# Layer 3: the spread maximum row added by VectorE instead of TensorE

## The diff under test

In layer 3 of both batches TensorE's B tile ends with the scores. A new step "spread" after "top" makes, once a batch, one 128 x 1024 tile in which each row holds the negated maxima, and ScalarE copies it to SBUF as MB (max_on_all_rows). VectorE then adds MB to each B tile while moving it from PSUM to a probs buffer, and ScalarE takes the exponential there in place. The PSUM tile is free after VectorE's addition. Layer 1 keeps its maximum pass. ORDER is new throughout.

```diff
--- before.py
+++ after.py
@@ -76,6 +76,7 @@
 
 
 LAST = (3, 1)
+SHIFTED = ((3, 0), (3, 1))
 
 
 def groups(L, b):
@@ -91,16 +92,16 @@
 
 
 ORDER = (
-    "NNVAAAAANANAAVATAAAABABABABAABPTBABPABABAPBAPABPAB"
...
-    "PEPPPPPPEPPPP"
+    "NNVAAAAANANAVAAATAAABABABABABAAPTABABAPABBPBABABPT"
...
+    "PPPPPPEPPPEPPPP"
 )
 
 
@@ -139,6 +140,8 @@
         if L in (0, 2) or g == 0:
             steps["A"] += [("A", L, b, g, t) for t in range(8)]
             steps["T"] += [("top", L, b, g)]
+            if (L, b) in SHIFTED:
+                steps["T"] += [("spread", L, b)]
         steps["B"] += [("B", L, b, g, t) for t in TILES[(L, b, g)]]
         if (L, b) == LAST:
             steps["P"] += [("PV1", L, b, g, t, 0) for t in range(8)] + [("oh", L, b, g)] + [
@@ -163,6 +166,10 @@
 
     def last_reader(s):
         kind, L = s[0], s[1]
+        if kind == "B" and s[1:3] in SHIFTED:
+            return "dve"
+        if kind == "spread":
+            return "act"
         if kind in ("A", "norm", "den", "bcast", "q", "k") or (kind, L) in (("v", 0), ("y", 2)):
             return "dve"
         if kind in ("B", "top", "fold") or (kind, L) in (("v", 1), ("v", 2), ("v", 3), ("y", 0)):
@@ -181,6 +188,8 @@
         return {s: n for n, s in enumerate([s for s in plan if s[0] in kinds and s[1] in layers])}
 
     b_no = number(("B",))
+    shift_no = {s: n for n, s in enumerate([s for s in b_no if s[1:3] in SHIFTED])}
+    spread_no = number(("spread",))
     b_order = list(b_no)
     half_no = number(("q", "k"))
     full_no = {s: n for n, s in enumerate([s for s in half_no if s[:2] != ("k", 2)])}
@@ -268,7 +277,7 @@
         RH = sb("recips_hi", [128, 128], F32R)
         RT = sb("recip_rows", [128, 128], F32R)
         lob = {(L, k): sb(f"lo_bias{L}_{k}", [128, 1]) for L in SPLIT for k in "kq"}
-        pick = sb("max_picker", [128, 128], F32R)
+        pick = sb("max_picker", [128, 2, C], F32R)
         w3vo = sb("w3vo", [C, C])
         b3eff = sb("b3eff", [C, 1])
         gb0 = sb("gamma_bo", [C, 1])
@@ -281,7 +290,8 @@
         eps = sb("eps", [C, 2])
         xsum = sb("x_sums", [C, B])
 
-        zeros = sb("zeros", [128, NKV])
+        MB = sb("max_on_all_rows", [128, N])
+        zeros = MB[:, 0:NKV]
 
         ps = ctx.enter_context(nc.psum_tensor("products", [128, RING, N], F32))
         acc = ctx.enter_context(nc.psum_tensor("attn_acc", [128, N], F32))
@@ -302,6 +312,7 @@
         max_folded = sem("max_folded")
         maxrows_in = [sem(f"maxrows_in{b}") for b in range(B)]
         pv_done = sem("pv_done")
+        shifted_exp = sem("shifted_exp")
         den_acc = sem("den_acc")
         acc_out = sem("acc_out")
         half_out = sem("half_out")
@@ -380,10 +391,27 @@
         norm_no = number(("norm",))
         halves = (slice(0, HALF), slice(HALF, N))
 
+        def wait_probs(eng, s):
+
+            if s in shift_no:
+                eng.wait_ge(shifted_exp, shift_no[s] + 1)
+            else:
+                wait_read(eng, s)
+
+        def wait_probs_free(eng, s):
+
+            n = b_no[s]
+            if n >= NP:
+                p = b_order[n - NP]
+                eng.wait_ge(pv_done, pv_done_at[p])
+                q = ("PV1", *p[1:4], max(p[4], 1), 0)
+                if q in den_no:
+                    eng.wait_ge(den_acc, den_no[q])
+
         def sum_exps(engine, eng, s):
 
             n = b_no[("B", *s[1:5])]
-            wait_read(eng, ("B", *s[1:5]))
+            wait_probs(eng, ("B", *s[1:5]))
             if s[4] == 1:
                 wait_sum_free(eng, s)
                 first_in = P[:, (n - 1) % NP, :]
@@ -440,13 +468,13 @@
             for b in range(B):
                 nc.gpsimd.memset(V2[b][:, :, :, :, :], 0.0).then_inc(cleared, 1)
                 nc.gpsimd.memset(MR[b][:, :].bitcast(F32), 0.0).then_inc(cleared, 1)
-            nc.gpsimd.memset(pick[:, :].bitcast(F32), 0.0).then_inc(cleared, 1)
+            nc.gpsimd.memset(pick[:, :, :].bitcast(F32), 0.0).then_inc(cleared, 1)
             pool.wait_ge(cleared, 9)
             for b in range(B):
                 nc.gpsimd.memset(V2[b][:, :, :, :, D2:D2 + 1], 1.0).then_inc(cleared, 1)
             for a in range(2):
                 pool.wait_ge(cleared, 11 + a)
-                nc.gpsimd.memset(pick[WIDE * a:WIDE * a + 1, :].bitcast(F32), 1.0).then_inc(cleared, 1)
+                nc.gpsimd.memset(pick[WIDE * a:WIDE * a + 1, a, :].bitcast(F32), 1.0).then_inc(cleared, 1)
             for s in plan:
                 if s in den_no and s[4] < POOL_SUM:
                     sum_exps(nc.gpsimd, pool, s)
@@ -529,14 +557,19 @@
                                          ACT.Identity).then_inc(read_act, 1)
                 elif kind == "B":
                     n = b_no[s]
+                    if s in shift_no:
+                        wait_read(act, s)
+                        nc.scalar.activation(P[:, n % NP, :], P[:, n % NP, :], ACT.Exp,
+                                             scale=SCALE[L]).then_inc(shifted_exp, 1)
+                        continue
                     wait_tile(act, s)
-                    if n >= NP:
-                        p = b_order[n - NP]
-                        act.wait_ge(pv_done, pv_done_at[p])
-                        q = ("PV1", *p[1:4], max(p[4], 1), 0)
-                        if q in den_no:
-                            act.wait_ge(den_acc, den_no[q])
+                    wait_probs_free(act, s)
                     nc.scalar.activation(P[:, n % NP, :], slot(s), ACT.Exp, scale=SCALE[L]).then_inc(read_act, 1)
+                elif kind == "spread":
+                    wait_tile(act, s)
+                    if spread_no[s]:
+                        wait_read(act, [q for q in shift_no if plan.index(q) < plan.index(s)][-1])
+                    nc.scalar.activation(MB[:, :], slot(s), ACT.Identity).then_inc(read_act, 1)
                 elif kind == "oh":
                     u = s[1:]
                     act.wait_ge(pv_done, half_pv)
@@ -590,7 +623,7 @@
                 ins.then_inc(dve_chain, 1)
                 dve.wait_ge(dve_chain, links[0])
 
-            nc.vector.memset(zeros[:, :], 0.0).then_inc(zeroed, 1)
+            nc.vector.memset(zeros, 0.0).then_inc(zeroed, 1)
             nc.vector.memset(eps[:, 0:1], EPS)
             link(nc.vector.memset(eps[:, 1:2], 16 * EPS))
             dve.wait_ge(w1_in, 16)
@@ -676,6 +709,12 @@
                         m4 = m[:, 0:16].rearrange("p (m n a) -> p m n a", m=4, n=2)
                         nc.vector.tensor_tensor(ZT[:, u % 2, :].rearrange("p (a m) -> p m a", a=2), m4[:, :, 0, :],
                                                 m4[:, :, 1, :], ALU.min).then_inc(max_folded, 1)
+                elif s in shift_no:
+                    n = b_no[s]
+                    wait_tile(dve, s)
+                    wait_read(dve, ("spread", L, b))
+                    wait_probs_free(dve, s)
+                    nc.vector.tensor_tensor(P[:, n % NP, :], slot(s), MB[:, :], ALU.add).then_inc(read_dve, 1)
                 elif kind == "den":
                     wait_tile(dve, s)
                     p = previous("bcast", s)
@@ -808,14 +847,14 @@
 
             pe.wait_ge(zeroed, 1)
             for i in range(WARMUP):
-                nc.tensor.matmul(slot(jobs[0])[:, 0:NKV], zeros[:, 0:128], zeros[:, :], start=True, stop=True)
+                nc.tensor.matmul(slot(jobs[0])[:, 0:NKV], zeros[:, 0:128], zeros, start=True, stop=True)
             for s in plan:
                 kind, L, b = s[0], s[1], s[2] if len(s) > 2 else None
                 if kind == "warm":
                     following = next(p for p in plan[plan.index(s):] if p in job)
                     if job[following] >= RING:
                         wait_read(pe, jobs[job[following] - RING])
-                    nc.tensor.matmul(slot(following)[:, 0:NKV], zeros[:, 0:128], zeros[:, :], start=True, stop=True)
+                    nc.tensor.matmul(slot(following)[:, 0:NKV], zeros[:, 0:128], zeros, start=True, stop=True)
                     continue
                 if kind == "ya":
                     s = ("y", L, b)
@@ -930,15 +969,21 @@
                                                   (FA, FB)[g][b][rows, halves[half]], start=True, stop=True)
                     else:
                         for h in halves:
-                            nc.tensor.matmul(slot(s)[:, h], FB[b][:, 128 * t:128 * (t + 1)], FA[b][:, h],
-                                             start=True, stop=False)
-                    if L in (1, 3):
+                            mm = nc.tensor.matmul(slot(s)[:, h], FB[b][:, 128 * t:128 * (t + 1)], FA[b][:, h],
+                                                  start=True, stop=s in shift_no)
+                    if L in (1, 3) and s not in shift_no:
                         if t == 0:
                             pe.wait_ge(cleared, 13)
                             pe.wait_ge(maxrows_in[b], max_count(L, b, g))
                         for i, h in enumerate(halves):
```

(24 more changed lines are left out.)

## The computation

```python
xn = group_norm(x)                       # 32 groups, then gn_w, gn_b
q, k, v = split(einsum('bchw,oc->bohw', xn, qkv_w) + qkv_b)   # each as [b, 1024, 128]
sim = einsum('bic,bjc->bij', q, k) * 128 ** -0.5
attn = softmax(sim, axis=-1)
out = einsum('bij,bjc->bic', attn, v)
out = einsum('bchw,oc->bohw', from_seq(out), out_w) + out_b
return out + x
```

## The kernel as it stood

| | |
|---|---|
| median of 3 runs | 370.57 us (369.66 to 370.78) |
| profiled execution | 369.77 us, its span 367.6 us |
| TensorE (PE) busy | 339.6 us (92%) |
| VectorE (DVE) busy | 246.5 us (67%) |
| ScalarE (ACT) busy | 192.3 us (52%) |
| GpSimd (POOL) busy | 52.0 us (14%) |
| the chain that ended last | PE 74%, DVE 17%, ACT 4%, issue 4% |

### Its profile

One profiled execution on the slowest core, in us unless ns is written; L12 is line 12 of the kernel. 1 busy time (PEld: TensorE's weight loads), 2 busy tenths in 40 slices (PEclk: granted clock), 3 DMA queues, 4 the chain that ended last, 5 costly groups with the idle time before them and its releaser, 6 DMA issues.

```text
span 367.6 us, 4597 instructions
## 1 busy us (share of the span) xinstructions
PE 339.6 (92%) x1766; PEld 147.7 (40%) x1766; DVE 246.5 (67%) x325; ACT 192.3 (52%) x235; POOL 52.0 (14%) x37
## 2 busy tenths in 40 slices
PE   8888989899899996899999999979999999999995
PEld 5343223333434442344343445534443343643441
DVE  2889796778889857498867437986981153890543
ACT  4454678877673477736556535237147725214310
POOL 5000000000006600000000425003210021005700
PEclk9885899999999999899999999999999999999999
DMA  7000000000000000000000000000000000000101
GB/s 295 30 0 2 0 3 1 0 2 0 2 0 2 0 0 2 2 2 2 0 4 0 2 0 0 2 0 1 3 2 4 0 0 2 0 0 2 57 0 57
DMA packets 1436, 4.43 MB, mean 12 GB/s; under 512 B 168, under 2 KB 520, under 8 KB 1288
## 3 DMA queue, kind: packets, MB, share of 16 engines
q1 hardware_dynamic: 1416, 4.15, 3.0%
HBM read 2.99 MB, written 1.05 MB: 11 GB/s over the span
## 4 chain that ended last, share of the span: by engine, by line
PE 74%; DVE 17%; ACT 4%; issue 4%; DVEq 0%; ACTq 0%
PE attn_acc L966 13%; PE attn_acc L960 11%; DVE neg_max L666 7%; PE products L933 7%; PE products L929 6%; PE products L918 5%; PE products L845 4%; PE products L879 4%; PE products L849 4%; PE products L857 3%; PE products L892 3%; PE products L941 2%; PE products L1015 2%; DVE neg_max L669 2%; ACT probs L539 2%
## 5 line engine op out<-in xcount | busy, mean ns | idle before, releaser
L539 ACT ACTIVATE probs<-products 128x1024 f32<-128x1024 f32 x128 | 126.9, 1025 | 86.2 <-PE products L941 50.1
L666 DVE TENSOR_REDUCE neg_max<-products 128x2 f32<-128x1024 f32 x64 | 75.9, 1219 | 14.8 <-PE products L879 14.4
L966 PE MATMUL attn_acc<-probs,v 128*128 128x512 f32 x128 | 64.0, 614 | 0.1
L960 PE MATMUL attn_acc<-probs,v 128*32 128x512 f32 x384 | 50.3, 612 | 0.1
L393 POOL TENSOR_TENSOR prob_sum<-prob_sum,probs 128x1024 f32<-128x1024 f32 x16 | 37.7, 2358 | 66.4 <-ACT probs L539 65.8
L669 DVE TENSOR_REDUCE neg_max<-products 128x1 f32<-128x1024 f32 x32 | 37.8, 1219 | 8.6 <-PE products L884 6.6
L393 POOL TENSOR_TENSOR prob_sum<-probs 128x1024 f32<-128x1024 f32 x4 | 9.4, 2360 | 229.9 <-ACT probs L539 229.9
L663 DVE TENSOR_REDUCE neg_max<-products 128x4 f32<-128x1024 f32 x32 | 37.7, 1219 | 4.1 <-PE products L892 3.6
L933 PE MATMUL products<-rows_a,rows_b 128*128 128x512 f32 x64 | 31.3, 611 | 0.5 <-ACT v L518 0.3
L966 PEld LDWEIGHTS attn_acc<-probs,v 128*128 128x128 f32 x128 | 21.8, 189 | 20.9 <-issue 17.1
L684 DVE RECIPROCAL recips<-products 128x128 f32<-128x128 f32 x10 | 9.6, 956 | 21.7 <-PE products L986 21.6
(11 more groups left out here) (140 smaller groups left out, 388.1 us busy)
## 6 DMA issues: line engine op xcount, KB each, us to landing
w<-w_rest SPq DMA_DIRECT2D x1, 1236.5 KB, 7.6
x<-x SPq DMA_DIRECT2D x2, 512.0 KB, 4.6
tmp<-row_selector SPq DMA_DIRECT2D x1, 512.0 KB, 8.4
y<-x SPq DMA_DIRECT2D x1, 512.0 KB, 2.6
y<-x SPq DMA_DIRECT2D x2, 256.0 KB, 2.0
w<-w_first SPq DMA_DIRECT2D x1, 147.0 KB, 2.2
rounded_a<-max_rows SPq DMA_DIRECT2D x8, 4.0 KB
max_half_rows<-max_rows SPq DMA_DIRECT2D x4, 4.0 KB
```

What stands on the lines that cost most here:

```text
L539: nc.scalar.activation(P[:, n % NP, :], slot(s), ACT.Exp, scale=SCALE[L]).then_inc(read_act, 1)
L666: nc.vector.tensor_reduce(out=m[:, 2 * t:2 * t + 2], in_=slot(s).rearrange("p (a n) -> p a n", a=2), op=ALU.max, axis=AX.X, negate=True).t ...
L960: mm = nc.tensor.matmul(acc[32 * j:32 * j + 32, h], lhs, P[:, b_no[q] % NP, halves[a]], start=t0 == 0 if L == 0 else t0 % 2 == 0, stop=t0 ...
L966: mm = nc.tensor.matmul(acc[:, h], V13[b][:, t0, :], P[:, b_no[q] % NP, h], start=t0 == first, stop=t0 == last)
```

## Timing with the edit

The kernel needs nearly the same time, 0.35% less.

The changed kernel took 368.91 us (median of 14 runs, 367.64 to 369.32) against 369.70 us for the kernel before in the same series: a ratio of 0.9965 with an interval of 0.9951 to 0.9979. By this ratio it is 1.3 us faster (the two medians differ by 0.8 us), about a third of the 4.1 us that the prediction summed up. The profiled execution took 369.29 us, its span was 367.2 us.

A forecast was written before the change was run, and what follows sets the result against it. TensorE was taken as the bound: 6.9 us of passes less 1.4 us of spreads leaves 5.5 us, counted as 2.7 us in batch 1 and 1.4 us in batch 0, 4.1 us in all: 366.5 us, range 362.0 to 371.0 us.

The forecast's parts named there:

- a gain of 1.4 us was booked for batch 0: Batch 0's layer 3: two or three additions fill VectorE beside layer 2's maxima, so only about half the batch's gain counts, 1.4 us.
- 2.7 us were won, as booked: Batch 1's layer 3: additions hidden behind 1.92 us of scores a tile, so nearly all of its 2.7 us is gained.
- the longer way from score to probability: Layer 3: it delays only the first product; in the tail many products of earlier tiles stand before the last one.
- 19.49 of 20 us busy as TensorE's limit: Where batch 0's layer 3 overlaps layer 2: TensorE, busy over 19 of 20 us at full clock, bounds the kernel.
- The forecast's rival: Batch 0: in-order additions hold up layer 2's maxima; 9.8 us in full less 5.5 saved, about 375 us; slower 0.15.
- two parts of that sum: Layer 3: each pass lost saves 0.43 us, 6.9 us over sixteen tiles; two spread steps cost about 1.4 us at most.
- the forecast 1.22 us: Layer 3 on VectorE: each of sixteen additions takes 1.22 us beside a busy GpSimd, 19.5 us in all.
- its bound of 0.73: Spread step on TensorE: a pair of rounded 128-row matmuls takes at most 0.73 us.

## Review

### Why the prediction was wrong: the order had a price, and the longer way needed it

The direction was right; the size was not: 1.3 us instead of 4.1 us.

**The main cause.** The change is two changes, and neither pays by itself. The additions in the old order made the kernel 2.40% slower, the new order with all maximum passes (the matmuls that add the row of maxima to a score tile) on TensorE 1.59% slower, both together 0.35% faster:

| | old order | new order |
|---|---|---|
| passes on TensorE | 1 | 1.0159 (1.0131 to 1.0186) |
| additions on VectorE | 1.0240 (1.0203 to 1.0276) | 0.9965 (0.9951 to 0.9979) |

Within the new order the additions are worth 1.94 points, about 7.2 us of 370; the new order takes 5.9 us of that back. (Counted the other way, the additions cost 8.9 us in the old order and the new order wins 10.2 us back.) The forecast priced the additions and took the order for free. That is the step that failed: no term of its sum stood for the new ORDER, though every engine follows it from the first step.

The traces of the kernel before and of the changed one, with spans of 367.6 and 367.2 us, show where the forecast was missed. Up to batch 0's layer 2 result 1.5 us were lost, where nothing was booked. From there to batch 1's layer 2 result 1.7 us were lost, and from that to the transpose of batch 1's row maxima in layer 3 0.9 us were won, where a gain of 1.4 us was booked for batch 0. Behind that transpose 2.7 us were won, as booked.

**Why the additions need the new order.** The prediction said that the longer way from score to probability delays only the first product. In the old order it does not: a product follows its tile's scores after few other steps. The clearest case is the kernel with additions in batch 0 alone and the old order again from batch 1's layer 2 result on. Behind that result it lost 1.6 us (66.6 instead of 65.0 us) with four passes fewer, at a granted clock of 1.00: TensorE waited 3.1 us in two waits for exponentials that come behind an addition.

With all additions in the old order TensorE waited 5.5 us in three such waits, and 2.7 us in two for the row of the spread step. The granted clock from 240 to 270 us was 0.81 to 0.85 instead of 1.00, and two tiles took over 3 us. Its first fall came behind a wait of 2.14 us for that row, which belongs to where the step was put and not to the old order as such; so a part of the 2.40%, not measured by itself, is the price of that place. A wait alone does not explain the fall of the clock: in the changed kernel a wait of 2.48 us at the same place left it at 1.00. From batch 1's layer 2 result to the end, where the clock was 1.00 and only 0.6 us of that wait fell, the old order with additions still took 64.8 us, against 65.0 before and 61.4 in the new order. The new order puts more scores ahead of the products; from batch 0's layer 2 result to the end its waits for exponentials are 0.8 us.

**The early steps.** The new order already differs in layer 0, where no addition exists. The old order with only its first 285 steps replaced took 370.87 us, 1.0022 of the kernel before, and the changed kernel with those steps put back took 367.66 us, 0.9936. About 1 us of the missing gain lies there. TensorE's mean clock from 30 to 60 us was 0.71 to 0.79 in four traces with the new steps and 0.81 to 0.86 in five with the old ones.

**Batch 0: TensorE does not bound there.** The prediction read 19.49 of 20 us busy as TensorE's limit and booked a gain of 1.4 us. But from batch 0's layer 2 result to batch 1's the time rose from 90.3 to 92.0 us. Around 246 us the chain runs through the group statistics, the normalised x and layer 2's projections, and TensorE waits 1.93 us there in the kernel before and 2.48 us in the changed one; busy shares over 20 us hide that.

```profile
244.29 0.36 PE L1024 MATMUL products<-mean_var,w 128*128 128x4 f32 x2 [1.93 <-DVE mean_var L762]
```

```profile
246.23 0.35 PE L1069 MATMUL products<-mean_var,w 128*128 128x4 f32 x2 [2.48 <-DVE mean_var L801]
```

The forecast's rival, that the additions on VectorE hold up that work, is not the reason either, taken alone: with the passes of batch 0's first four tiles back on TensorE, and so no addition left in that stretch, it took 92.2 us. Nor is the spread step: the new order without it, and with all passes on TensorE, took 94.4 us there, of which some 1.3 us are two tiles at a low clock. With the old order and passes the stretch took 90.3 us in three kernels, with the new order and additions in batch 0 92.0 us in three. So the new order costs there with additions and without; the old order with additions was no better (98.0 us). Only four of batch 0's additions run in that stretch. The other four run behind it and did pay: with additions in batch 1 alone, in the same order, the part from batch 1's layer 2 result to the end took 62.7 us, with both batches' 61.4 us.

**Batch 1: the term held, its parts did not.** The prediction had 2.7 us there. From the transposed maxima to the end of the span the kernel before took 367.6 less 326.7, that is 40.9 us, and the changed one 367.2 less 329.0, that is 38.2 us: 2.7 us. The rows of the two transposes, before and after:

```profile
326.67 0.27 PE L910 MATMUL products<-w,neg_max 128*8 128x128 f32 x1
```

```profile
329.01 0.27 PE L949 MATMUL products<-w,neg_max 128*8 128x128 f32 x1 [0.58 <-DVE neg_max L702]
```

But two parts of that sum were off and nearly cancelled, which was luck. A tile fell from 2.35 to 1.72 us, so a pass was worth 0.63 us, not 0.43: the 0.43 us counted only to the next tile's start, and that tile's scores then took 1.92 us instead of 1.72. Eight passes at that price are 5.0 us. And the first tile starts 3.6 us after the transpose (332.62 us) instead of 1.7 us (328.37 us): the spread takes 0.58 us of that, a further pair of matmuls of the product with v that the new order has there 0.86 us, and a wait for VectorE's sum of the probs 0.47 us. That leaves 3.1 us; where the other 0.4 us went was not traced.

**What held.** An addition took the forecast 1.22 us, beside a busy GpSimd too, and the spread pair 0.58 us, under its bound of 0.73.

**Open.** Which of the moved steps costs the 1.7 us between the two layer 2 results was not isolated; 1.1 us of it is there when layer 2's projection of the queries starts (36.7 us after the first of these results before, 37.8 us in the changed kernel). Giving batch 0's first four tiles their pass again cost 1.4 us by the ratios, but nothing in the one trace, whose run took 369.28 us where the median was 370.66. Eight of its twelve runs had a mean granted clock of 0.951 to 0.955, against 0.963 in the trace; what lowered it is not shown.

### What to carry to other kernels

Where all engines follow one hand-made order, a change that moves work from one engine to another has to be priced with the order it needs: run the two apart, old work in the new order and new work in the old one, before believing a sum of durations. A step taken off the busiest engine pays only where that engine has the next thing ready to do; a longer way between two of its steps must be filled with other work, or its waits take the gain. Look at what ends the waits inside a stretch, not at its busy share.

### What was not expected of the hardware

Four f32 score matmul instructions took 1.72 us a tile back to back, but 1.92 us when rounded matmuls of the maximum pass stood between tiles. So the 0.43 us pass cost 0.63 us, and the start-to-start time of its neighbours must be read as well.

In the kernel with all additions in the old order, waits of about 2 us on TensorE were followed by stretches in which a 1.72 us tile took over 3 us, with a granted clock of 0.81 to 0.85 in the windows from 240 to 270 us. The Trainium skill (TensorE: Matmul & The Clock Gate, section "Part 1: The HAM clock gate (the "warmup" mystery)") says that the gate sets the clock by how busy TensorE has recently been; this trace agrees, with a clock of 0.50, the lower of its two levels, from 244 to 246 us behind a wait of 2.14 us and from 250 to 253 us behind one of 2.38 us. A wait by itself does not tell, as the changed kernel kept 1.00 behind one of 2.48 us; what made the difference is not shown.
